# Reordered input loads, a third input buffer, and moved weight splits in a gated cross-attention and expert block

### What is the reference?

```python
x = x + tanh(g_xattn[0]) * xattn(layernorm(x), ctx_1024, mask, Wq, bq, Wk, bk, Wv, bv, Wo, bo)  # 16 heads of 8
x = x + tanh(g_ffn[0]) * ffn(layernorm(x), ln_g, ln_b, Wq, ..., b2)

def ffn(x, ...):
    h = layernorm(x, ln_g, ln_b)
    q, k, v = heads(h @ Wq), heads(h @ Wk), heads(h @ Wv)       # 16 heads of 64
    q, k = l2norm(q) * q_scale, l2norm(k) * k_scale
    attn = softmax(where(causal, q @ k.T * 10.0, -1e9))
    h = layernorm(merge(attn @ v) @ Wo, ln_g, ln_b)
    gate = softmax(h @ gate_w + gate_b)                         # 8 experts, all of them computed
    hid = gelu(einsum('bsd,edf->bsef', h, w1) + b1)             # 512 wide
    exp_out = einsum('bsef,efd->bsed', hid, w2) + b2
    return layernorm(einsum('bse,bsed->bsd', gate, exp_out), ln_g, ln_b)
```

### Which lines change?

- The inputs `x_in`, `c_in` and `m_in` have three buffers instead of two. SyncE issues the loads of tiles 1 and 2 ahead of the self-attention weights; the loads of tiles 3 and 4 stand ahead of `w1` and of `w2`.
- The set-up of the small rows, biases and gates moves from step 0 to steps 2 and 3 on PE, DVE, ACT and POOL. The two gate scalars are loaded by ACT's queue instead of POOL's.
- The three low parts of the self-attention weights are made by POOL in steps 4 and 5 instead of by DVE in steps 0 and 3.
- All high parts of `w1` and `w2` are made by ACT in steps 5 to 8, two a step. All their low parts are made by DVE in steps 18 to 21, two a step, instead of by POOL, which made three early and the others in or after the last steps.
- The softmax sums, the turn and the copy of the last group's gates move from the last steps into the mixture's first group (blocks 12, 24 and 26).

```diff
+        INB = 3
+        x_in = sb("x_in", [P, INB, D])
...
 SyncE:
             sp.dma_start(xw[:, 0, :], xwq).then_inc(xw_in, 16)
+            sp.dma_start(c_in[:, 0, :], c_t[0:P]).then_inc(cm_ins[0], 16)
...
-            for j, w in enumerate((wq, wk, wv)):
-                sp.dma_start(wqkv[:, j, :], w).then_inc(wqkv_in[j], 16)
+            load(1)
+            sp.dma_start(xw[:, 3, :], xwo).then_inc(rows_in, 16)
...
-            load(1)
+            load(2)
+            for j, w in enumerate((wq, wk, wv)):
+                sp.dma_start(wqkv[:, j, :], w).then_inc(wqkv_in[j], 16)
             sp.dma_start(gate_ws[:, :], gate_w).then_inc(small_in, 16)
             sp.dma_start(wo_s[:, :, :], wo.rearrange("(c p) d -> p c d", p=P)).then_inc(small_in, 16)
+            def reload(t):
+                sp.wait_ge(s["x_biased"], t + 1 - INB)
+                sp.wait_ge(s["x_turned"], t + 1 - INB)
+                load(t)
+            reload(INB)
             (w1 loads)
+            reload(INB + 1)
             (w2 loads)
-            for t in range(TILES - 2):
-                sp.wait_ge(s["x_biased"], t + 1)
-                sp.wait_ge(s["x_turned"], t + 1)
-                load(t + 2)
+            for t in range(INB + 2, TILES):
+                reload(t)
 POOL:
+                if t == 4:
+                    low(wqkv_lo, wqkv, wqkv_hi, slice(0, 1), wqkv_high, 1, wqkv_low)
...
+                if t == 5:
+                    low(wqkv_lo, wqkv, wqkv_hi, slice(2, 3), wqkv_high, 3, wqkv_low)
...
-                if t == 28:
-                    low(w2_lo, w2_whole, w2_hi, quarter(1), w2_high, 2, w2_low)
...
+                if t == 3:
+                    pool.wait_ge(bias_made, 2)
+                    keep_x(0)
...
-            low(w2_lo, w2_whole, w2_hi, quarter(2), w2_high, 3, w2_low)
-            low(w2_lo, w2_whole, w2_hi, quarter(3), w2_high, 4, w2_low)
-            low(w1_lo, w1_whole, w1_hi, quarter(2), w1_high, 3, w1_low)
             keep_bias(3)
-            low(w1_lo, w1_whole, w1_hi, quarter(3), w1_high, 4, w1_low)
 ACT:
+                if t in (5, 6):
+                    high(w1_hi, w1_whole, quarter(2 * (t - 5)), w1_in[2 * (t - 5)], w1_high)
+                if t in (7, 8):
+                    high(w2_hi, w2_whole, quarter(2 * (t - 7)), w2_in[2 * (t - 7)], w2_high)
...
-            high(w1_hi, w1_whole, quarter(2), w1_in[2], w1_high)
-            high(w1_hi, w1_whole, quarter(3), w1_in[3], w1_high)
...
+                if k == 26:
+                    group_done(act, "g_turned", TILES)
+                    act.copy(gT[:, GROUPS - 1, :], ps_y[0:E * PER, 0:P]).then_inc(s["g_copied"], 1)
 DVE:
-                if t == 0:
+                if t == 2:
                     dve.wait_ge(rows_turned, 1)
                     dve.tensor_copy(cols[:, :], ps_y[:, 0:ROWS]).then_inc(cols_made, 1)
...
-                if ends(t, 9):
+                if ends(t, 9) and t < TILES + 8:
                     group_done(dve, "g_exped", n[9])
...
+                if t in (18, 19, 20, 21):
+                    q = t - 18
+                    low(w1_lo, w1_whole, w1_hi, quarter(q), w1_high, q + 1, w1_low)
...
+                if t in (18, 19, 20, 21):
+                    q = t - 18
+                    low(w2_lo, w2_whole, w2_hi, quarter(q), w2_high, q + 1, w2_low)
...
+                    if k == 12 and first:
+                        group_done(dve, "g_exped", TILES)
+                        dve.tensor_reduce(b_gs[:, :], ...)
 PE:
+                    if k == 24 and first:
+                        ...
+                        pe.transpose(ps_y[0:E * PER, 0:P], gates[:, GROUPS - 1, :, :]...)
```

More of the change, by code:

```diff
@@ L121, in gated_block @@
         shared = (nc.sbuf_base + 31) // 32 * 32
-        x_in = sb("x_in", [P, 2, D])
-        c_in = sb("c_in", [P, 2, D])
-        m_in = sb("m_in", [P, 2, 2, S], I32)
+        INB = 3
+        x_in = sb("x_in", [P, INB, D])
+        c_in = sb("c_in", [P, INB, D])
+        m_in = sb("m_in", [P, INB, 2, S], I32)
         x_stat = sb("x_stat", [P, 6])
@@ L202, in gated_block @@
         y_all = over("y_all", [P, TILES * D])
-        cst_in, xw_in, xwo_in, bqk_in, rows_in = sem("cst_in"), sem("xw_in"), sem("xwo_in"), sem("bqk_in"), sem("rows_in")
+        cst_in, xw_in, bqk_in, rows_in = sem("cst_in"), sem("xw_in"), sem("bqk_in"), sem("rows_in")
         tanh_in, bcast_in, small_in = sem("tanh_in"), sem("bcast_in"), sem("small_in")
@@ L210, in gated_block @@
         wqkv_low, w1_low, w2_low = sem("wqkv_low"), sem("w1_low"), sem("w2_low")
-        x_ins, c_ins, m_ins = ([sem(f"{n}{p}") for p in range(2)] for n in ("x_ins", "c_ins", "m_ins"))
+        x_ins, cm_ins = ([sem(f"{n}{p}") for p in range(INB)] for n in ("x_ins", "cm_ins"))
         xw_turned, xw_copied, rows_turned, cols_made = sem("xw_turned"), sem("xw_copied"), sem("rows_turned"), sem("cols_made")
@@ L253, in landed @@
         def landed(eng, sems, tile, each=1):
-            eng.wait_ge(sems[tile % 2], 16 * each * (tile // 2 + 1))
+            eng.wait_ge(sems[tile % INB], 16 * each * (tile // INB + 1))
         def places(t):
@@ L290, in load @@
             def load(t):
-                p = t % 2
+                p = t % INB
                 sp.dma_start(x_in[:, p, :], x_t[t * P:(t + 1) * P]).then_inc(x_ins[p], 16)
-                sp.dma_start(c_in[:, p, :], c_t[t * P:(t + 1) * P]).then_inc(c_ins[p], 16)
+                sp.dma_start(c_in[:, p, :], c_t[t * P:(t + 1) * P]).then_inc(cm_ins[p], 16)
                 for h in range(2):
-                    sp.dma_start(m_in[h * S:(h + 1) * S, p, :, :], m_t[:, 2 * t:2 * t + 2, :]).then_inc(m_ins[p], 16)
+                    sp.dma_start(m_in[h * S:(h + 1) * S, p, :, :], m_t[:, 2 * t:2 * t + 2, :]).then_inc(cm_ins[p], 16)
             sp.dma_start(x_in[:, 0, :], x_t[0:P]).then_inc(x_ins[0], 16)
@@ L303, in _ @@
             for h in range(2):
-                sp.dma_start(m_in[h * S:(h + 1) * S, 0, :, :], m_t[:, 0:2, :]).then_inc(m_ins[0], 16)
-            sp.dma_start(xw[:, 3, :], xwo).then_inc(xwo_in, 16)
-            for j, w in enumerate((wq, wk, wv)):
-                sp.dma_start(wqkv[:, j, :], w).then_inc(wqkv_in[j], 16)
+                sp.dma_start(m_in[h * S:(h + 1) * S, 0, :, :], m_t[:, 0:2, :]).then_inc(cm_ins[0], 16)
+            load(1)
+            sp.dma_start(xw[:, 3, :], xwo).then_inc(rows_in, 16)
             for r, v in ((ROW_BV, xbv), (ROW_G, ln_g), (ROW_B, ln_b)):
@@ L370, in _ @@
         def _(pool):
-            for j, v in enumerate((g_xattn, g_ffn)):
-                pool.dma_start(gates_in[:, j:j + 1], v.partition_broadcast(P)).then_inc(tanh_in, 16)
             for tile, v in ((bo_b, xbo), (g_b, ln_g), (b_b, ln_b), (gate_bb, gate_b)):
@@ L379, in low, with keep_x @@
                 pool.tensor_tensor(lo[:, part, :], whole[:, part, :], hi[:, part, :].bitcast(F32), ALU.subtract).then_inc(made, 1)
+            def keep_x(tile):
+                landed(pool, x_ins, tile)
+                done(pool, "x1_made", tile - 1)
+                pool.tensor_tensor(x_keep[:, tile % 2, :], x_in[:, tile % INB, :], tg_bo[:, :], ALU.add).then_inc(s["x_biased"], 1)
             def keep_bias(g):
@@ L420, in body @@
                                        ALU.mult)
-                if t == 21:
-                    low(w2_lo, w2_whole, w2_hi, quarter(0), w2_high, 1, w2_low)
                 if has(t, 4):
@@ L437, in body @@
                                       ALU.subtract).then_inc(s["h_low"], 1)
-                if t == 6:
-                    low(w1_lo, w1_whole, w1_hi, quarter(0), w1_high, 1, w1_low)
                 if has(t, 6):
@@ L443, in body @@
                                        ALU.subtract).then_inc(s["b_shifted"], 1)
-                if t == 22:
-                    low(w1_lo, w1_whole, w1_hi, quarter(1), w1_high, 2, w1_low)
                 if t == 18:
@@ L455, in body @@
                 if has(t, 2):
-                    landed(pool, m_ins, t - 2, 2)
-                    pool.tensor_scalar(x_bias[:, at[2], :, :], m_in[:, at[2], :, :], 0.0, NEVER_X, ALU.is_equal,
+                    landed(pool, cm_ins, t - 2, 3)
+                    pool.tensor_scalar(x_bias[:, at[2], :, :], m_in[:, (t - 2) % INB, :, :], 0.0, NEVER_X, ALU.is_equal,
                                        ALU.mult)
@@ L464, in body @@
                     keep_bias(1)
[L465 to L470, removed]
+                if has(t, 2) and t > 2:
+                    keep_x(t - 2)
                 if has(t, 1):
                     done(pool, "x_rstd", n[1])
-                    pool.tensor_scalar(x_n[:, :], x_in[:, at[1], :], x_mv[:, 0:1], x_ln[:, 1:2], ALU.subtract,
+                    pool.tensor_scalar(x_n[:, :], x_in[:, (t - 1) % INB, :], x_mv[:, 0:1], x_ln[:, 1:2], ALU.subtract,
                                       ALU.mult).then_inc(s["x_normed"], 1)
@@ L482, in body @@
                     pool.tensor_tensor(b_ln[:, 1:2], b_ln[:, 0:1], eps2[:, 3:4], ALU.pow).then_inc(s["b_rstd"], 1)
```

(92 more changed lines are left out.)

### What did one profiled run look like?

The page is one execution under the profiler, slowest core; times in us unless marked ns, Lnnn a source line. Parts: engine busy times, 40 slices in busy tenths (PEclk is TensorE's granted clock), DMA queues, the critical chain, the costliest instruction groups (busy, mean ns, idle before and its releaser), DMA issues.

```text
span 542.1 us, 12523 instructions
## 1 busy us (share of the span) xinstructions
PE 461.2 (85%) x4795; PEld 375.1 (69%) x4795; DVE 414.1 (76%) x717; ACT 367.1 (68%) x650; POOL 283.9 (52%) x280
## 2 busy tenths in 40 slices
PE   0235777999999999999988887579999999999994
PEld 0223565888888888888877676347888888888882
DVE  0225778889888889888887542498888988988997
ACT  4313478888888888888877556446777776777772
POOL 2324699988999989999886563790000000000000
PEclk9999699999999999999999898879999999999998
DMA  7930000000000000000000000411100410140030
GB/s 195 295 86 12 5 16 16 17 16 17 4 17 16 16 17 18 3 16 3 1 2 2 2 4 1 131 36 50 39 2 1 135 41 0 31 143 0 0 77 20
DMA packets 24392, 20.38 MB, mean 38 GB/s; under 512 B 6699, under 2 KB 18790, under 8 KB 24342
## 3 DMA queue, kind: packets, MB, share of 16 engines
q1 hardware_dynamic: 23718, 19.28, 11.7%
q0 software_dynamic: 192, 0.20, 0.5%
q10 hardware_dynamic: 432, 0.20, 0.1%
HBM read 18.56 MB, written 1.11 MB: 36 GB/s over the span
## 4 chain that ended last, share of the span: by engine, by line
PE 51%; POOL 18%; DVE 14%; ACT 10%; issue 7%; DVEq 0%; POOLq 0%; ACTq 0%
PE ps_q L969 7%; PE ps_q L971 6%; PE ps_q L970 6%; PE ps_y L1108 5%; PE ps_t L1019 5%; POOL b_sh L442 5%; DVE b_mx L779 3%; DVE a_ss L771 3%; DVE b_sh L776 3%; PE ps_t L970 3%; PE ps_t L971 3%; PE ps_t L969 3%; PE ps_s L970 3%; PE ps_s L971 3%; ACT a_sq L590 2%
## 5 line engine op out<-in xcount | busy, mean ns | idle before, releaser
L723 DVE TENSOR_TENSOR hid_lo<-hid,hid_hi 128x512 fp32r<-128x512 f32 x128 | 95.0, 747 | 17.0 <-ACT hid_hi L528 14.5
L500 POOL TENSOR_TENSOR y_v<-y_mv,eps 128x4 f32<-128x4 f32 x3 | 0.6, 200 | 136.6 <-DVE y_mv L893 136.6
L537 ACT ACTIVATE hid<-ps_t,cols 128x512 f32<-128x512 f32 x62 | 42.7, 689 | 26.2 <-PE ps_t L971 26.2
L537 ACT ACTIVATE hid<-ps_s,cols 128x512 f32<-128x512 f32 x62 | 42.7, 689 | 23.8 <-PE ps_s L971 21.5
L969 PE MATMUL ps_q<-hid_hi,w_hi 128*128 128x512 f32 x128 | 52.5, 410 | 4.2 <-DVE hid_lo L723 4.0
L970 PE MATMUL ps_q<-hid_lo,w_hi 128*128 128x512 f32 x128 | 51.6, 403 | 0.0
L971 PE MATMUL ps_q<-hid_hi,w_lo 128*128 128x512 f32 x128 | 51.3, 401 | 0.0
L528 ACT CAST hid_hi<-hid 128x512 fp32r<-128x512 f32 x64 | 39.8, 621 | 5.5 <-PE ps_q L971 0.3
L442 POOL TENSOR_TENSOR b_sh<-b_sh,b_mx 128x1024 f32<-128x1024 f32 x16 | 30.5, 1905 | 20.2 <-DVE b_mx L779 20.2
L1108 PE MATMUL ps_y<-wo_s,b_aT 128*128 128x128 f32 x256 | 32.5, 281 | 5.1 <-ACT b_aT L674 5.0
L1019 PE MATMUL ps_t<-cst,a_qk 128*128 128x128 f32 x256 | 33.6, 274 | 2.8 <-DVE a_qk L835 2.8
(11 more groups left out here) (203 smaller groups left out, 1410.5 us busy)
## 6 DMA issues: line engine op xcount, KB each, us to landing
gate_rows<-gates_dram SPq DMA_DIRECT2D x32, 256.0 KB, 5.0
w_whole<-in_L_ffn_w_dram SPq DMA_DIRECT2D x8, 512.0 KB, 8.1
x_in<-in_x_dram SPq DMA_DIRECT2D x16, 64.0 KB, 1.8
m_in<-in_mask_BxSxS_if_dram SPq DMA_DIRECT2D x32, 32.0 KB, 2.1
c_in<-in_ctx_dram SPq DMA_DIRECT2D x15, 64.0 KB, 1.9
out_dram<-y_all SPq DMA_DIRECT2D x3, 256.0 KB, 2.4
wqkv_whole<-in_L_ffn_Wq_dram SPq DMA_DIRECT2D x1, 512.0 KB, 7.5
wqkv_whole<-in_L_ffn_Wk_dram SPq DMA_DIRECT2D x1, 512.0 KB, 8.5
```

What stands on the lines that cost most here:

```text
L537: act.activation(hid[:, k % RING, :], hid_bank(g, k), ACT.Gelu_apprx_tanh, bias=cols[:, ROW_B1 + k:ROW_B1 + k + 1]).then_inc(hid_done, 1)
L723: dve.tensor_tensor(hid_lo[:, k % RING, :], hid[:, k % RING, :], hid_hi[:, k % RING, :].bitcast(F32), ALU.subtract).then_inc(lo_done, 1)
```

### How fast was the old version?

| what | value |
|---|---|
| median of 3 runs | 543.76 us (542.91 to 545.35) |
| profiled execution, its own time | 543.91 us |
| profiled execution, span of the trace | 542.1 us |
| PE busy | 461.2 us (85%) |
| DVE busy | 414.1 us (76%) |
| ACT busy | 367.1 us (68%) |
| POOL busy | 283.9 us (52%) |
| ACT cast `hid_hi<-hid`, 128x512, mean | 621 ns |
| POOL subtraction `b_sh<-b_sh,b_mx`, 128x1024, mean | 1905 ns |

### What did the forecast say?

The prediction took PE to bound the full stretch, with gains only while the pipeline fills and where the mixture begins: 543.8 - 11 (filling) - 10 (mixture's start) + 2 (low parts on VectorE) = about 525 us, 513 to 535 in 8 of 10 cases.

### What happened to the run time?

New time over old: 0.9563, so faster.

The changed kernel took 519.97 us in the median (519.89 to 520.72, 4 runs), the kernel before 543.64 us on the same chip. The ratio is 0.9563, with a 95% interval of 0.9539 to 0.9587. The profiled execution took 520.72 us, and the span of its trace is 518.9 us, 23.2 us less than before.

A forecast was written before the change was run, and what follows sets the result against it.

The forecast's parts named there:

- step on the full stretch: In the full stretch PE is the bound, busy 97.87 of 100 us, and the change takes no matmul away.
- The start: Pipeline filling: VectorE waits about 26 us for DMA (small rows, then tile 2's input); part returns, 11 us kept as gain.
- What the start gives back: Filling: tile 2's remaining chain, POOL's bias wait, its low parts (1.9 us each) and ACT's casts (1.2 us each) return part.
- The beginning of the mixture: At 340 to 360 us, without the 5.33 us gates wait and two slowed subtractions, PE goes on almost at once: 10 us.
- The draining steps: Eight new low parts cost VectorE about 1.3 us each, where it has room but steps are latency chains: 2 us lost.
- The way to end slower: Steps 18 to 21: VectorE's low parts take about 5.5 us each beside POOL, start gains little: 553 us; slower 0.04.

### Why was the prediction right in the sum, and where it was not?

The prediction was 525 us (513 to 535), and the measured time is 520.0 us. Its step on the full stretch held: TensorE is busy 97.5 of 100 us there, and 97.9 before, and the lead of 11.67 us was the same at tile 11 as at tile 3.

**The start: right in size, 11 us forecast and 11.67 us kept, but the reason given for it was only half right.** The prediction added two DMA waits of VectorE, for the small rows until 16.9 us and for tile 2 until 31.8 us, to 26 us, of which all but 11 us would come back. The first scores came 18.66 us earlier, and 6.99 us came back. Both parts were too large by 7 to 8 us and cancelled, so that the size came out is partly luck. The two waits don't add. Only the one that ends last counts, tile 2's, whose input was issued behind 4 MB of expert weights. With tile 2 (and the tiles after it) put back behind them, rows and tile 1 left early, the kernel took 538.4 us, 18.4 us more than the changed one, and the first score maximum went from 18.1 back to 36.9 us (36.8 before the change); with the whole old order of the loads the kernel took 536.7 us. This place in the list of loads is the main cause of the outcome. Without it tile 11 came 5.4 us later than before the change, though its first scores came at the same time: the rest of the change costs time at the start.

The Trainium skill, "DMA: Bandwidth & Descriptors", section "Queues, rings and completion order", says that each DMA engine consumes the descriptors of a ring in order. The traces agree: tile 2's statistics, which waited for its load, began 5.9 us after its issue behind the weights and 1.8 us after its issue ahead of them. The larger part of the delay is the issue itself: with a free buffer and no semaphore to wait for, it came at 25.9 us behind the weights and at 10.3 us ahead of them.

**What the start gives back: forecast, but put down to the wrong engine in part.** 6.99 of 18.66 us were lost again. The prediction named POOL's wait for the bias, its three low parts and ScalarE's casts. The wait, with four small instructions of POOL behind it, stands in the trace where the first 3.2 us are lost; no run took it out. Moving the low parts to VectorE changed the time from 520.0 to 519.2 us, with overlapping intervals: the two places cost the same, and what the low parts cost in themselves is not shown. About 1.3 us of the rest are TensorE's granted clock in that one execution: 0.59 in the 2.5 us in which it makes tile 2's scores. Three other kernels with these low parts on POOL had 1.00 there, and from tile 1's first maximum to tile 2's they took 16.09 to 16.10 us instead of 17.43, as with the low parts on VectorE (16.12 us). The casts were not tried by themselves.

**The beginning of the mixture: right mechanism, too small.** 10 us were forecast, 14.24 us were measured, from the last gate maximum to the second weighted expert output, and this term is the main error of the sum. The prediction took off the wait of 5.33 us for the last gates and the slowness of two subtractions; in its rows they are 5.55 - 1.30 = 4.25 us too long, 9.6 us with the wait. But everything that VectorE did beside POOL's low parts was slow, the casts and the next subtractions too. It also left out TensorE's clock after such a stall. With the gates alone put back into the last steps the kernel took 527.4 us: TensorE idled 5.27 us, its granted clock averaged 0.65 in the 5 us behind, and the stretch became 7.49 us longer. With four low parts alone put back on POOL it took 526.4 us, and the stretch became 6.83 us longer, with casts of 2.6 us instead of 0.42 us as long as POOL was at it. There too the granted clock fell, to a mean of 0.66 from 345 to 350 us. The two add up to 14.32 us, close to the 14.24 us, though neither puts back a fifth low part and ScalarE's casts that stood there before.

The Trainium skill, "SBUF — State Buffer", section "Who interferes with whom", says that VectorE's two-input instructions in SBUF and its fast copies contend with GpSimd for one shared pair of ports, and that the loser waits for a whole instruction. The trace agrees for the low parts: each of VectorE's instructions there took 2.58 to 2.75 us, one low part of POOL 2.6 us. It does not agree for POOL's power for the gates, which reads SBUF too: VectorE's subtractions ran at 0.69 us beside it.

**The draining steps: 2 us forecast, 2.92 us lost.** The eight low parts on VectorE took 1.2 to 2.8 us each, and they slowed POOL's small instructions beside them (a cast of 0.29 us took 1.29 us). With four of them removed again, 1.70 us came back; kernels with all eight differ among themselves by up to 1.9 us in these steps, so the sizes are rough.

**The way to end slower,** low parts of about 5.5 us each on VectorE, did not happen; the longest took 2.82 us. Nor do the figures given for it make the 553 us: eight times 5.5 - 1.3 us are 34 us, and on top of 525 us they alone would make 559 us.

In sum, 18.66 - 6.99 - 2.92 + 14.24 = 22.99 us, of 23.2 us by the spans.

### What carries over to other kernels?

Where an engine waits for several loads in turn, price only the wait that ends last: one small input behind megabytes of weights can hold a whole pipeline, and an extra buffer brought nothing to the first scores here until the load was also issued early. Where two engines slow each other, count every instruction of the stretch and not the two that stand out. Four weight subtractions cost 6.83 us at the crowded seam between two stages and all eight about 2.9 us some steps earlier. Compare single traces with care: a milestone moved by 1.3 us here with TensorE's granted clock alone.

### What was not expected of the hardware?

- With the last gates put back, a stall of 5.27 us on TensorE came with a stretch 7.49 us longer: the granted clock averaged 0.67 and 0.65 in the two windows of 5 us with the stall and behind it, a mix of its two levels of 1.2 and 2.4 GHz, and matmuls started 0.43 us apart instead of 0.24 us. In the kernel before, the window from 350 to 355 us, right behind the same stall, had 0.50, the lower level. The Trainium skill, "TensorE: Matmul & The Clock Gate", "Part 1: The HAM clock gate", describes such a gate that activity releases; the trace agrees: the clock was low behind the stall, and 1.00 from 345 to 350 us with TensorE busy throughout.
- POOL's power on 32 elements a partition took 5.76 us, three times its subtraction on 1024 elements (1.90 us). In the changed kernel VectorE's subtractions ran at 0.69 us all through it (335.05 to 340.81 us), so this long instruction of POOL did not hold them as the low parts did:

```profile
335.05 5.76 POOL L418 TENSOR_TENSOR b_ge<-eps,b_ge 128x32 f32<-128x32 f32 x1
```

- With tile 2's load behind the expert weights, four loads of 512 KB each kept SyncE's queue issuing for 9.46 us, where the four ahead of them took 3.71 us, so that loads far behind in the list were not even issued before 25.87 us.
